# Expert products in scaled fp16 halves on 128 rows, with the down product split and interleaved

## The edit

The gate, up and down weights, the tokens and the hidden features are scaled by powers of two (those of the weights from the maximum of each expert's matrix, spread over the partitions by GpSimd) and split into a high and a low fp16 half. The 192 features are laid on rows as 128 and 64; a second block of 128 rows holds the last 64 features twice, so that one matmul covers high by high and low by high of that block, and a matmul of 64 rows covers the rest. The token rows in memory carry their last 64 features twice, by a second store in the mixer stage. The down product is made of three fp16 products. It is issued in four blocks of 114 tokens, between the gate tiles of the next chunk. Tokens are gathered three chunks ahead into four buffers. ScalarE makes the high halves and scales the output; DVE makes the low halves.

```diff
-ROW = D + EXPERTS
+TAIL = D - 128
+ROW = D + TAIL + EXPERTS
...
                     sp.dma_start(tiles(x2_d)[s][i][:, :, 0:D], x2[s][:]).then_inc(x2_out[s], 16)
+                    sp.dma_start(tiles(x2_d)[s][i][:, :, D:D + TAIL], x2[s][:, :, 128:D]).then_inc(tail_out[s], 16)
...
             def step(i, k):
                 n = LOCAL * i + k
+                if k % NCHUNK == 0 and coming(i, k) is not None:
+                    spread_max(*coming(i, k))
+                ahead = after(i, k, 3)
+                if exists(*ahead):
...
-                pool.wait_ge(o_ready, n + 1 + 1)
+                    gather(ahead[1])
+                pool.wait_ge(o_ready, CH * n + CH + 2)
                 pool.sem_inc(pool_turn, 1)
                 scatter_add(k)
...
+            def gate_up(i, k, f):
...
+                pe.wait_ge(gated, FT * n + f + 1)
+                cut = slice(f * 128, f * 128 + 128)
+                for ps, wh, wl in ((g_ps[b], wgh[x], wgl[x]), (u_ps[b], wuh[x], wul[x])):
+                    pe.matmul(ps[:, 0:WIDE], wh[:, 0, cut], xh[s][:, 0], start=True, stop=False)
+                    pe.matmul(ps[:, 0:WIDE], wl[:, cut], xh[s][:, 0], start=False, stop=False)
+                    pe.matmul(ps[:, 0:WIDE], wh[:, 0, cut], xl[s][:, 0], start=False, stop=False)
+                    pe.matmul(ps[:, 0:WIDE], wh[:, 1, cut], xh[s][:, 1], start=False, stop=False)
+                pe.matmul(g_ps[b][:, 0:WIDE], wgh[x][0:TAIL, 1, cut], xl[s][0:TAIL, 1], start=False, stop=True)
+                mm = pe.matmul(u_ps[b][:, 0:WIDE], wuh[x][TAIL:128, 1, cut], xl[s][TAIL:128, 1], start=False, stop=True)
+                mm.then_inc(gu_ready, 1)
+
+            def down(i, k, j):
...
+                if j == 0:
+                    pe.wait_ge(h_split, FT * n + FT)
+                pe.wait_ge(o_ready, CH * n + j + 1)
...
                 for f in range(FT):
...
-                        mm = pe.matmul(o_ps[:, j // 2, j % 2 * D:j % 2 * D + D], h[s][:, f, j * HALF:j * HALF + HALF],
-                                       wd[x][:, f], start=(f == 0), stop=(f == FT - 1))
+                    pe.matmul(out, hh[s][:, f, cut], wdh[x][:, f], start=(f == 0), stop=False)
+                    pe.matmul(out, hh[s][:, f, cut], wdl[x][:, f], start=False, stop=False)
+                    mm = pe.matmul(out, hl[s][:, f, cut], wdh[x][:, f], start=False, stop=(f == FT - 1))
                 mm.then_inc(down_ready, 1)
 
+            def step(new, old, far):
+                for f in range(FT):
+                    if new is not None:
+                        gate_up(*new, f)
+                    if 1 <= f <= CH and old is not None:
+                        down(*old, f - 1)
+                    if f == 3 and far is not None:
+                        transpose_x(*far)
...
+            def gate(i, k, f):
...
+                v.scalar_tensor_tensor(hf[b][:], u_ps[b][:, 0:WIDE], unit[x][:, 1:2], g[b][:], ALU.mult, ALU.mult)\
+                    .then_inc(gated, 1)
+                v.drain()
+                v.tensor_copy(hh[s][:, f], hf[b][:])
+                v.drain()
+                v.tensor_tensor(hl[s][:, f], hf[b][:], hh[s][:, f], ALU.subtract).then_inc(h_split, 1)
+
+            def step(new, old, far):
                 for f in range(FT):
...
+                    if f == 4 and far is not None:
+                        low_x(*far)
+                    if new is not None:
+                        gate(*new, f)
+                        prep = coming(*new)
+                        if f % 2 and prep is not None:
+                            q = new[1] % NCHUNK
+                            if q == 0:
+                                max_weights(*prep, f // 2)
+                            elif q == 1 and f == 5:
+                                lift_weights(*prep)
+                            elif q >= 2:
+                                low_weights(*prep, 3 * (q % 2) + f // 2)
```

More of the change, by code:

```diff
@@ L1385, in mixer_out_phase @@
             pe_turn = sem("pe_turn")
-            h1_out, x2_out, x2t_out, lt_out = [[sem(f"{n}_out{s}") for s in range(2)] for n in ("h1", "x2", "x2t", "lt")]
+            h1_out, x2_out, tail_out, x2t_out, lt_out = [[sem(f"{n}_out{s}") for s in range(2)] for n in (
+                "h1", "x2", "tail", "x2t", "lt")]
             block = c3.enter_context(nc.Block())
@@ L1392, in _ @@
                 sp.dma_start(gw[:], gate_wt.rearrange("(c p) e -> p c e", p=KP)).then_inc(gw_in, 16)
-                for o in (h1_out, x2_out, x2t_out, lt_out):
+                for o in (h1_out, x2_out, tail_out, x2t_out, lt_out):
                     for s in range(2):
@@ L1541, in step @@
                     v.wait_ge(x2_out[s], 16 * i + 16)
+                    v.wait_ge(tail_out[s], 16 * i + 16)
                     v.wait_ge(t_ready, n + 1)
@@ L1998, in expert_phase @@
     LOCAL = 2 * NCHUNK
-    SEED = NCHUNK + 2
+    LANES = 4
     with ExitStack() as ctx:
-        wg = [kit.sb(ctx, f"we_g{x}", [KP, KC, FEXP], F32) for x in range(2)]
-        wu = [kit.sb(ctx, f"we_u{x}", [KP, KC, FEXP], F32) for x in range(2)]
-        wd = [kit.sb(ctx, f"we_d{x}", [128, FT, D], F32) for x in range(2)]
-        idx = [kit.sb(ctx, f"idx{x}", [HALF, HIS], I32) for x in range(2)]
[L2005 to L2012, removed]
+        wgr, wur = [[kit.sb(ctx, f"we_{n}_raw{x}", [128, 2, FEXP], F32) for x in range(2)] for n in ("g", "u")]
+        wdr = [kit.sb(ctx, f"we_d_raw{x}", [128, FT, D], F32) for x in range(2)]
+        wgh, wuh = [[kit.sb(ctx, f"we_{n}_hi{x}", [128, 2, FEXP], F16) for x in range(2)] for n in ("g", "u")]
+        wgl, wul = [[kit.sb(ctx, f"we_{n}_lo{x}", [128, FEXP], F16) for x in range(2)] for n in ("g", "u")]
+        wdh, wdl = [[kit.sb(ctx, f"we_d_{n}{x}", [128, FT, D], F16) for x in range(2)] for n in ("hi", "lo")]
+        wmax = kit.sb(ctx, "we_max", [128, 3], F32)
+        wall = kit.sb(ctx, "we_max_all", [128, 3], F32)
+        power = [kit.sb(ctx, f"we_power{x}", [128, 3], F32) for x in range(2)]
+        lift = [kit.sb(ctx, f"we_lift{x}", [128, 3], F32) for x in range(2)]
+        unit = [kit.sb(ctx, f"we_unit{x}", [128, 3], F32) for x in range(2)]
+        idx = [kit.sb(ctx, f"idx{x}", [HALF, HIS], I32) for x in range(2)]
+        xg = [kit.sb(ctx, f"ex_xg{s}", [HALF, CH, ROW], F32) for s in range(LANES)]
+        sc = [kit.sb(ctx, f"ex_sc{s}", [HALF, CH], F32) for s in range(LANES)]
+        xh = [kit.sb(ctx, f"ex_x_hi{s}", [128, 2, WIDE], F16) for s in range(2)]
+        xl = [kit.sb(ctx, f"ex_x_lo{s}", [128, 2, WIDE], F16) for s in range(2)]
@@ L2013, in expert_phase @@
         g = [kit.sb(ctx, f"ex_g{b}", [128, WIDE], F32) for b in range(2)]
-        h = [kit.sb(ctx, f"ex_h{s}", [128, FT, WIDE], F32) for s in range(2)]
+        hf = [kit.sb(ctx, f"ex_h{b}", [128, WIDE], F32) for b in range(2)]
+        hh = [kit.sb(ctx, f"ex_h_hi{s}", [128, FT, WIDE], F16) for s in range(2)]
+        hl = [kit.sb(ctx, f"ex_h_lo{s}", [128, FT, WIDE], F16) for s in range(2)]
         o = [kit.sb(ctx, f"ex_o{s}", [HALF, CH, D], F32) for s in range(2)]
-        t_ps = kit.ps(ctx, "ex_t_ps", [KP, KC, 512])
+        t_ps = kit.ps(ctx, "ex_t_ps", [128, 2, 512])
@@ L2021, in expert_phase @@
         w_in = [sem(f"ex_w_in{x}") for x in range(2)]
-        w_split = sem("ex_w_split")
-        x_split = sem("ex_x_split")
+        max_ready, max_all, lifted = sem("ex_max_ready"), sem("ex_max_all"), sem("ex_lifted")
+        w_hi, w_split = sem("ex_w_hi"), sem("ex_w_split")
         idx_ready = sem("ex_idx_ready")
-        x_in = [sem(f"ex_x_in{s}") for s in range(2)]
-        t_ready = sem("ex_t_ready")
-        t_copied = sem("ex_t_copied")
+        x_in = [sem(f"ex_x_in{s}") for s in range(LANES)]
+        t_ready, x_hi, x_split = sem("ex_t_ready"), sem("ex_x_hi"), sem("ex_x_split")
         sc_ready = sem("ex_sc_ready")
@@ L2030, in expert_phase @@
         silu_ready = sem("ex_silu_ready")
-        h_ready = sem("ex_h_ready")
+        gated = sem("ex_gated")
+        h_split = sem("ex_h_split")
         down_ready = sem("ex_down_ready")
@@ L2035, in expert_phase, with after, exists, chunks @@
         o_free = sem("ex_o_free")
-        pool_turn = sem("ex_pool_turn")
-        sp_turn = sem("ex_sp_turn")
+        pool_turn, sp_turn = sem("ex_pool_turn"), sem("ex_sp_turn")
         block = ctx.enter_context(nc.Block())
+        def after(i, k, d):
+            return (i + (k + d) // LOCAL, (k + d) % LOCAL)
+        def exists(i, k):
+            return not (type(i) is int and i >= EXPERTS // 2)
+        def chunks(step):
+            def one(i, k):
+                new, far = after(i, k, 1), after(i, k, 2)
+                step(new if exists(*new) else None, (i, k), far if exists(*far) else None)
+            return one
         def turn(engine, step):
+            one = chunks(step)
             with engine.Fori(0, EXPERTS // 2 - 1) as i:
                 for k in range(LOCAL):
-                    step(i, k, False)
+                    one(i, k)
```

(226 more changed lines are left out.)

28 lines of the change are left out of this document (6 added, 22 removed).

## What the kernel has to compute

```python
scores = sigmoid(x @ gate_weight.T)                    # x: (14592, 192)
topk_score, topk_ids = top_k(scores.T, 1824)           # 16 experts
xg = x[topk_ids]                                       # (16, 1824, 192)
gate = silu(einsum('ecd,efd->ecf', xg, Wg))            # f = 768
up = einsum('ecd,efd->ecf', xg, Wu)
out = einsum('ecf,edf->ecd', gate * up, Wd)
out = out * topk_score[..., None]
y = zeros((n, d)).at[topk_ids.reshape(-1)].add(out.reshape(-1, d))
```

## Where the time went without the edit

| What | Value |
|---|---|
| Time, median of 3 runs (lowest, highest) | 5807.23 us (5791.16, 5816.0) |
| The profiled execution: its own time, its span | 5807.1 us, 5805.3 us |
| Busy over the span: PE, DVE, ACT, POOL | 66%, 62%, 28%, 19% |
| 4600 to 4900 us (expert stage): PE, DVE, ACT, POOL busy | 291.60, 123.32, 52.48, 151.57 us of 300 |
| Granted clock of PE from 4300 to 5500 us | 1.00 |
| Expert stage: time of its eight transposes per chunk | 0.94 us |
| Expert stage: DVE low part of a chunk's tokens, 96x912 | 1.10 us |

### One profiled run, no edit

How to read it: one execution, slowest core, us unless ns; L and a number is a source line. 1 busy time by engine, 2 the same in 40 slices (tenths; PEclk the granted TensorE clock), 3 DMA queues, 4 the chain that set the end, 5 groups by cost and what they waited for, 6 DMA issues and landing times. The chain is left out here.

```text
span 5805.3 us, 78444 instructions
## 1 busy us (share of the span) xinstructions
PE 3818.4 (66%) x25875; PEld 2750.9 (47%) x25875; DVE 3618.3 (62%) x4921; ACT 1641.9 (28%) x1966; POOL 1098.9 (19%) x748
## 2 busy tenths in 40 slices
PE   1554456111113774999841742899889999999998
PEld 0332233000002552444310321677689998889898
DVE  4665665899997995333368766777744444444433
ACT  0221212211112994666574210111111111111111
POOL 0000000111112440000000000000045555555554
PEclk8766667555555555555565555999899999999999
DMA  8777774644441331222253540222222323232321
GB/s 240 214 227 219 204 217 142 148 120 120 119 105 47 92 91 37 99 99 99 99 174 87 177 109 1 60 65 63 62 54 43 56 44 56 43 56 43 55 43 26
DMA packets 406115, 588.20 MB, mean 101 GB/s; under 512 B 111484, under 2 KB 336040, under 8 KB 393448
## 3 DMA queue, kind: packets, MB, share of 16 engines
q1 hardware_dynamic: 252008, 481.49, 29.5%
q0 software_dynamic: 102400, 47.31, 5.7%
q10 hardware_dynamic: 51584, 57.61, 3.4%
HBM read 391.92 MB, written 193.78 MB: 101 GB/s over the span
## 5 line engine op out<-in xcount | busy, mean ns | idle before, releaser
L2205 DVE TENSOR_TENSOR ex_h<-ex_u_ps,ex_g 128x456 f32<-128x456 f32 x384 | 242.9, 632 | 602.2 <-ACT ex_g L2166 602.2
L2166 ACT ACTIVATE ex_g<-ex_g_ps 128x456 f32<-128x456 f32 x384 | 211.7, 551 | 1273.9 <-PE ex_u_ps L1769 1273.9
L2079 POOL DMA_INDIRECT out_dram<-ex_o,idx x256 | 471.5, 1842 | 461.7 <-DVE ex_o L2214 403.2
L610 PE MATMUL s_ps<-kb,qb 16*114 16x228 bf16 x1536 | 121.6, 413 | 655.1 <-DVE absmax L630 626.5
L2144 PE MATMUL ex_o_ps<-we_d,ex_h 128*114 128x192 f32 x3072 | 515.5, 328 | 35.0 <-DVE ex_h L2205 35.0
L2144 PEld LDWEIGHTS ex_o_ps<-we_d,ex_h 128*114 128x114 f32 x3072 | 495.9, 178 | 49.8 <-DVE ex_h L2205 44.0
L349 PE MATMUL qv_ps<-xt,w_in_f 96*96 96x456 f32 x512 | 287.4, 726 | 258.7 <-ACT qk L434 229.9
L1073 ACT ACTIVATE cx_a<-cx_s_ps,scalars 114x1368 int16<-114x1368 f32 x256 | 357.1, 1401 | 188.8 <-PE cx_s_ps L1028 187.7
L629 DVE TENSOR_REDUCE rowmax<-s_ps 114x1824 f32 x192 | 393.0, 2047 | 15.1 <-PE s_ps L610 15.1
L610 PEld LDWEIGHTS s_ps<-kb,qb 16*114 16x114 bf16 x1536 | 52.4, 190 | 724.2 <-DVE absmax L630 695.3
L630 DVE TENSOR_REDUCE absmax<-s_ps 114x1824 f32 x192 | 393.0, 2047 | 0.0
(11 more groups left out here) (299 smaller groups left out, 7656.5 us busy)
## 6 DMA issues: line engine op xcount, KB each, us to landing
patch_in<-in_patches_dram SPq DMA_DIRECT2D x112, 1344.0 KB, 10.9
qk_columns<-qk ACTq DMA_DIRECT2D x32, 684.0 KB, 4.2
qf<-qk_columns SPq DMA_DIRECT2D x256, 85.5 KB, 3.6
kf<-qk_columns SPq DMA_DIRECT2D x256, 85.5 KB, 3.7
context_t<-cx_out SPq DMA_DIRECT2D x32, 684.0 KB, 3.4
mo_c<-context_t SPq DMA_DIRECT2D x32, 684.0 KB, 4.0
h_tokens<-h ACTq DMA_DIRECT2D x32, 342.0 KB
x_columns<-xt ACTq DMA_DIRECT2D x32, 342.0 KB, 22.0
```

The lines of the kernel that those rows point to most:

```text
L2079: nc.gpsimd.indirect_dma_start(out=out_d, out_offset=bass.IndirectOffsetOnAxis(ap=idx[x][:, q * CH + j:q * CH + j + 1], axis=0), in_=o[k % ...
```

## A guess before measuring

TensorE was taken to bound the expert stage, with GpSimd close behind: 19.6 us per chunk instead of 24.30 saves 64 x 4.7 = 300 us, about 20 us are given back, giving 5,530 us, range 5,430 to 5,640.

## Timing with the edit

Change in run time: -4.2%.

| | before | after |
|---|---|---|
| Median of 4 runs (lowest, highest), us | 5802.3 (5791.16, 5816.0) | 5563.74 (5547.36, 5571.61) |
| Ratio | | 0.9578, 95% interval 0.9551 to 0.9604 |
| The profiled execution: own time, span, us | 5807.1, 5805.3 | 5547.36, 5545.5 |
| First gate matmul of the expert stage, us from the start | 4224.11 | 4240.95 |
| From there to the end of the span, us | 1581.2 | 1304.6 |

The change made the kernel faster by 4.2%, 239 us between the medians. In the expert stage of the profiled pair 277 us went; the stage began 17 us later.

A forecast was written before the change was run, and what follows sets the result against it.

The forecast's parts named there:

- TensorE paces the stage: Expert stage: TensorE fills each chunk's 24.30 us before the change and still sets the pace after it, at 19.6 us.
- The sum by columns: Expert-stage matmuls priced by column count: tiles 12.5 us per chunk at 208 ns each, 72 down passes at 88 ns, 6.3 us.
- The fear that an fp16 down matmul keeps the 168 ns of an fp32 pass: Down product: at 168 ns per matmul it takes 12.1 us, a chunk 25.5 us, the kernel about 5,905 us; slower 0.04.
- 18.5 to 19.7 us: TensorE's need per expert-stage chunk: 19.7 us, perhaps 18.5 if fp16 matmuls run slightly faster or the half-height ones overlap.
- 19.6 us per chunk: Expert stage: the chunk time taken for the forecast, saving 64 x 4.7 = 300 us.
- The two half-height matmuls: Gate/up tiles: their possible overlap was one reason TensorE might need 18.5 instead of 19.7 us per chunk.
- caps the gain just below TensorE: GpSimd in the expert stage: 12.59 us from first scatter to next gather plus 6.03 us for four gathers, 18.6 us in series.
- VectorE's bursts: Expert stage: VectorE's work stays under 17 us per chunk, but comes in bursts that may stall the double-buffered tiles.
- hide the wait ahead of the down product: Expert stage: interleaving hides TensorE's wait before the down product; no size given.
- The smaller terms: Longer start (maxima, scaling) and second store of row tails in the mixer stage: together give back about 20 us.
- The saving of 300 - 20 = 280 us: Whole kernel: 300 us saved over 64 expert-stage chunks, less about 20 us for longer start and second store.

## Looking back

### Why the prediction came out right, and which of its terms did not

**Main cause.** The kernel became 239 us faster (5802.3 to 5563.74) because TensorE, which sets the pace of the expert stage, needs 18.5 us per chunk of 456 tokens instead of 24.3: six gate/up tiles fell from 2.50 to 1.93 us each, the down product from 8.06 to 6.1 us. Over 64 chunks that is 370 us, of which 92 were given back in waits, most of them at the 15 boundaries between experts. The interleaving is what lets the shorter matmuls count: with the down product put back behind its own chunk, and all else as changed, the kernel took 5,898 us, 1.7% more than before the change. No run takes the fp16 operands and the packing of rows apart; by the rows, a tile lost 0.42 us by two matmuls fewer and 0.16 us because ten go at 192 instead of 208 ns.

**TensorE paces the stage: right.** The sum by columns, at the old pace of 208 ns per matmul, gave 12.5 us for the tiles and 6.3 for the down product; measured were 11.6 and 6.1. The fear that an fp16 down matmul keeps the 168 ns of an fp32 pass did not come true: one takes 82 ns. With the transposes (0.78 us) this is 18.5 us, the lower end of the 18.5 to 19.7 us that the prediction allowed. That its 19.6 us per chunk came near the measured mean of 20.0 is in part luck: TensorE came out 1.1 us cheaper, and waits of 1.4 us, which had no number in the sum, took its place.

**The two half-height matmuls: they overlap, and nothing is won.** They start within 0.01 us of each other (4703.40). But the start before them and the start after them are 0.29 to 0.30 us away instead of 0.19, so the pair and the matmul ahead of it take 0.59 us, as three would in series. The Trainium skill, TensorE: Matmul & The Clock Gate, Part 3, says that matmuls in different row groups run concurrently, with starts about 4 ns apart; the trace agrees on the overlap, and shows 0.10 us more on either side of the pair, which the section does not give. Why, no run here shows.

**GpSimd "caps the gain just below TensorE": right, and closer than the 18.6 us of the prediction.** Its series of gathers, scatters and landings (the wait until a scatter's rows are in memory) takes 18.5 to 22.8 us a chunk, 79.4 us in the expert from 4618 us on, where TensorE's four chunks, with the boundary, take 79.2. The added time lies in landings of 7.3 to 8.7 us instead of 4.2, once per expert, when 2 MB of weights are loaded at the same time (in the last two experts, with nothing left to load, they stayed at 4.1), and in single scatters of 2.6 us instead of 1.85. The runs show that TensorE's waits come first and GpSimd's limit right behind them. With the last of the next expert's weight halves made two tiles earlier, which removes TensorE's wait, the stage took 39 us less; with GpSimd's wait for its landings moved behind the next gathers, 5 us less; with both, 80 us less (5,473 us for the kernel).

**VectorE's bursts: named, but put in the wrong place.** The prediction said that they may stall the double-buffered tiles, with no number for it. The tiles hardly stall (6.6 us in seven places from 4300 to 5400 us). The last low half of an expert's weights is made after the sixth tile, when TensorE has nothing else to do; it waits 3.5 us and then runs at half clock for about 3 us. That is 5.1 us at 15 boundaries, 77 us; with 15 us at the six returns of the loop over pairs of experts the mean is 20.0 us per chunk, not 19.6. In the rows the granted clock behind that wait is 0.50, 1.2 instead of 2.4 GHz, and it is full again 3 to 4 us after the wait ends; a wait of 1.62 us at a loop return is not followed by it, one of 3.11 us at another is. The Trainium skill, TensorE: Matmul & The Clock Gate, Part 1, says that TensorE falls to the lower of its two clocks when it idles and returns to the higher when it is busy again; the trace agrees.

**The interleaving: it held, but its worth was missed.** The prediction let it "hide the wait ahead of the down product" and gave it no number; in the kernel before that wait was only 0.53 us. But the change itself makes that wait long: splitting the hidden features gives VectorE 1.80 us per tile where it had 0.63, and its work of 14.8 us per chunk outlasts the 12.5 us of the tiles and transposes. With the down product behind its own chunk TensorE waited 4.75 us per chunk for it and the clock fell to 0.89; the kernel took 334 us more. The sum came out right because the interleaving was part of the change.

**The smaller terms.** 20 us were allowed for a longer start and for the second store of row tails. From the first weight load to the first gate matmul 37.2 us passed instead of 23.3, 14 us more. The store cost nothing: the row stores of the mixer stage spread over 255 us before and after. The saving of 300 - 20 = 280 us was too large by 40 against the medians, by 20 against the profiled pair; the 0.4 us per chunk above make 26 us, and the start gave 6 us less back than allowed. The rest between the two is the spread of single executions: the profiled one was the fastest of four (5547 to 5572 us).

### What to carry to other kernels

When a faster engine gets near to a second one, ask for the second one's whole series, waits for its own transfers included; here two series of 79 to 81 us an expert lay on top of each other, and taking the wait out of one alone gave half of what it gave with the other one shortened too. When a change moves work to an engine that was half idle, compare that engine's work per chunk, and the delay with which it can begin, with the stretch that it has before its result is wanted, not with the whole chunk: 14.8 us fitted into a chunk of 18.5 us, but not, begun 2.8 us late, beside tiles and transposes of 12.5 us. A wait of 3.5 us on TensorE is to be priced with the slow matmuls behind it, here 1.6 us more.

### What the runs showed of the hardware that was not expected

- Two 64-row matmuls of 456 columns ran at the same time, but saved nothing among 128-row ones: the starts before and after the pair are 0.29 to 0.30 us away instead of 0.19.
- An fp32 matmul of 192 columns stood in the trace as two passes of 168 ns each (the 24 of a down product as 48); an fp16 one of the same size took 82 ns, so the three that replace it took 246 ns against 336.
- After a wait of 3.06 us the first 1.2 us of matmuls still ran at full clock and the next 3.4 us at half (with the down product in place); after one of 3.47 us (4639.19) it was about 0.5 and 3.4 us.
- Four scatters of a chunk landed 4.2 us after the last of them was issued, but 7.3 to 8.7 us when a weight load ran beside them.
